# Entry of attention in a new order, and tail and last stage by two tiles, in a four-part transformer block

### What does this kernel compute?

```python
x = x + state_space(ctx_1024, layernorm(x))        # scan over 256 positions, 16 states
x = x + ffn(layernorm(x))                          # below
x = x + einsum(layernorm(x), softmax(energy))      # second attention, energy from ctx_1024 alone
x = x + bit_ffn(layernorm(x))

# ffn: rms norm -> attention (16 heads of 128, 4 key heads, rope, causal) -> + h
#      rms norm -> mixture of 8 experts, best 2 of each row -> + h
# bit_ffn: bit(silu(bit(x, gate)) * bit(x, val), out), 256 -> 1024 -> 256
def bit(x, w, b):
    scale = 127.0 / clip(max(abs(x), axis=-1), 1e-05)
    x_dq = clip(round(x * scale), -128, 127) / scale
    gamma = clip(mean(abs(w)), 1e-05)
    w_dq = clip(round(w / gamma), -1, 1) * gamma
    return x_dq @ w_dq.T + b
```

### What was edited?

In the entry: `wq` is subtracted by head pairs and only after `xn`; the scan's last product goes by halves of the columns, so that the first two batches' rows come first; epsilon is the bias of the root instead of an addition of its own; the norms of tiles 4 to 7 and the remaining `x_hat` come later; the weights' sums of magnitudes (`absolute`) are placed otherwise. In the tail: combining, norms, turning and second attention go by pairs of tiles, with `x_hat` and `x_n` made on ScalarE; quantisation of `x` goes by pairs, four tiles ahead of the loop and the others in it at n = 0 and 2. In the last stage: the rounded hidden rows are turned as float32 with the rounding constant still in them and the constant is subtracted on the way out of PSUM, in place of an instruction of its own (`hq`); the scale is made of three small instructions in place of four (and another for the factor of the output). The last store is split in two.

```diff
 # GpSimd
-            for i, (lo, raw, hi) in enumerate(((wk_lo, wk_s, wk_hi), (wv_lo, wv_s, wv_hi), (wq_lo, wq_s, wq_hi))):
+            for i, (lo, raw, hi) in enumerate(((wk_lo, wk_s, wk_hi), (wv_lo, wv_s, wv_hi))):
                 pool.wait_ge(a_whi, i + 1)
                 pool.tensor_tensor(lo[:], raw[:], hi[:].bitcast(F32), ALU.subtract).then_inc(a_wlo, 1)
+            def low_queries(pairs):
+                for p in pairs:
+                    a, b = 2 * p * HD, 2 * (p + 1) * HD
+                    pool.tensor_tensor(wq_lo[:, :, a:b], wq_s[:, :, a:b], wq_hi[:, :, a:b].bitcast(F32), ALU.subtract).then_inc(a_wlo, 1)
...
-            for i in range(5):
-                turn(0, i)
+            pool.wait_ge(a_whi, 3)
+            pool.wait_ge(a_xn, 2)
+            low_queries((0, 1, 2))
+            turn(0, 0)
+            low_queries((3,))
+            turn(0, 1)
...
 # ScalarE
-                act.activation(sd[:, 4 * c:4 * c + 4], var[:, 4 * c:4 * c + 4], ACT.Sqrt).then_inc(ln_act, 1)
+                spread_of = {"root": mv[:, 4 * c:4 * c + 4, 1], "root_hat": rr[:, 4 * c:4 * c + 4]}[name]
+                act.activation(sd[:, 4 * c:4 * c + 4], spread_of, ACT.Sqrt, bias=eps_s[:]).then_inc(ln_act, 1)
...
-            absolute(0)
             root("root", 0)
             root("root_hat", 0)
-            absolute(1)
+            second_weights()
...
             transposed(0)
+            absolute(0)
             root("root", 1)
             root("root_hat", 1)
+            absolute(1)
             absolute(2)
...
+            for b in range(B):
+                deviation("", b)
+                normalised(x_hat, "", b)
+                if b:
+                    third_input(b - 1)
...
-                act.activation(hid_r[:, k, :], hid_f[:, k, :], ACT.Identity, scale=g_h[:, k, 2:3], bias=round_s[:, 0:1])\
-                    .then_inc(f_hround, 1)
-                act.wait_ge(f_hround, n + 1)
-                act.activation(hq[:, k, :], hid_r[:, k, :], ACT.Identity, bias=round_s[:, 1:2]).then_inc(f_hq, 1)
+                act.activation(hid_r[:, k, :], hid_f[:, k, :], ACT.Identity, scale=s_h[:, k:k + 1], bias=round_s[:, 0:1]).then_inc(f_hround, 1)
...
-                act.activation(hqT[:, k, :, :], ps_b(5).rearrange("p (a t) -> p a t", a=HT), ACT.Copy).then_inc(f_hTs, 1)
+                act.activation(hqT[:, k, :, :], ps[:, 6:8, :].rearrange("p c (a t) -> p (c a) t", t=P), ACT.Identity, bias=round_s[:, 1:2])\
+                    .then_inc(f_hTs, 1)
...
 # TensorE
-                    last = pe.transpose(ps_b(5)[:, i * P:i * P + P], hq[:, k, i * P:i * P + P], ident_b[:])
+                    last = pe.transpose(bank(6 + i // 4, i % 4 * P, i % 4 * P + P), hid_r[:, k, i * P:i * P + P], ident_s[:])
...
 # VectorE, entry
             normed(0, True)
             add_scan(2)
             add_scan(3)
-            x_hats(2, 4)
+            x_low(0)
             dve.wait_ge(dve_m, DVE_M[("x1", 3)])
-            statistics(ln_dve, DVE_N[("stats", 1)] - 1, 4, NT)
-            x_low(0)
-            layernorm(1)
-            for i in range(5):
+            measure_rows(1)
+            rope(0, 0, FIRST_BANK)
+            spread_ratio(1)
+            rope(0, 1, FIRST_BANK)
+            root_inverse(1)
+            for i in (2, 3, 4):
                 rope(0, i, FIRST_BANK)
...
             inverse(0, 0)
+            x_hats(2, NT)
...
 # VectorE, last stage
             for n in range(NT):
                 k = n % 2
                 hidden_product(n, k)
                 scale_hidden(n, k)
-                if n + 2 < NT:
-                    quantise_x(n + 2, k)
+                if n in (0, 2):
+                    quantise_x(n // 2 + 2)
                 if n:
                     add_y(n - 1, 1 - k)
```

More of the change, by code:

```diff
@@ L77 @@
                *[(n, h) for h in range(EH) for n in ("delta", "du")], ("inv1",),
-               *[("y", h, c) for h, c in HC], *[("x1", b) for b in range(B)], ("gam",), ("gam_r",))
-DVE_N = counts(*[(n, c) for c in (0, 1) for n in ("stats", "mean", "var", "rstd", "rstd2", "ratio", "var_hat", "rr")])
+               *[("y", h, c) for c, h in HC], *[("x1", b) for b in range(B)], ("gam",), ("gam_r",))
+DVE_N = counts(("stats", 0), ("mean", 0), ("rstd", 0), ("rstd2", 0), ("ratio", 0), ("rr", 0), ("stats", 1), ("mean", 1),
+               ("rstd", 1), ("rstd2", 1), ("ratio", 1), ("rr", 1))
 ACT_N = counts(*[(n, c) for c in (0, 1) for n in ("root", "root_hat")])
@@ L91 @@
                ("row_sum",), ("lim_sum",), ("used",), ("expert_f",), ("expert",), ("index",), ("over",), ("out",), ("spare",))
[L92 to L96, removed]
+DVE_T = counts(("stats", 0), ("mean", 0), ("rstd", 0), ("shift", 0), ("stats", 1), ("mean", 1), ("rstd", 1), ("shift", 1),
+               ("stats", 2), ("mean", 2), ("rstd", 2), ("shift", 2), ("stats", 3), ("mean", 3), ("x", 0), ("rstd", 3), ("shift", 3),
[3 rows of a table added]
+ACT_T = counts(*[("root", 0), ("x_hat", 0), ("root", 1), ("x_hat", 1), ("x3T", 0), ("root", 2), ("x_hat", 2), ("x3T", 1),
+                 ("root", 3), ("x_hat", 3), ("x3T", 2), ("root2", 0), ("x_n", 0), ("x3T", 3)],
+               *[(n, b) for b in range(1, B) for n in ("root2", "x_n")])
+PE_T = counts(("x3T", 0), ("x3T", 1), ("x", 0), ("x3T", 2), ("x", 1), ("x3T", 3), ("x", 2), ("x", 3))
 POOL_M = counts(("pads",), ("decay",), ("ones",), ("ones_b",), ("tables",), ("blank",), ("rows",), ("norm1",))
@@ L274, in program @@
         x3T = sb("x3T", [P, KD, T], stack=fin)
-        xq_f = sb("xq_f", [P, 2, D], stack=fin)
-        xq = sb("xq", [P, 2, D + P], BF16, stack=fin)
+        xq_f = sb("xq_f", [P, NT, D], stack=fin)
+        xq = sb("xq", [P, NT, D + P], BF16, stack=fin)
         xqT = sb("xqT", [P, 2, KD + 1, P], BF16, stack=fin)
         rest_x = sb("rest_x", [P, 2], stack=fin)
-        x_n = sb("x_n", [P, 2, D], stack=fin)
-        g_x = sb("g_x", [P, 2, 6], stack=fin)
-        g_h = sb("g_h", [P, 2, 6], stack=fin)
+        x_n = sb("x_n", [P, NT, D], stack=fin)
+        shift = sb("shift", [P, NT], stack=fin)
+        m_x = sb("m_x", [P, NT], stack=fin)
+        l_x = sb("l_x", [P, NT], stack=fin)
+        s_x = sb("s_x", [P, NT], stack=fin)
+        u_x = sb("u_x", [P, 2, NT], stack=fin)
+        m_h = sb("m_h", [P, 2], stack=fin)
+        l_h = sb("l_h", [P, 2], stack=fin)
+        s_h = sb("s_h", [P, 2], stack=fin)
+        u_h = sb("u_h", [P, 2], stack=fin)
         gate_f = sb("gate_f", [P, 2, HID], stack=fin)
@@ L417, in _ @@
                     .then_inc(e_back[i], 16)
-            for lo, hi in ((0, 4), (4, 6), (6, NT)):
+            for lo, hi in ((0, 4), (4, 6), (6, NT - 1), (NT - 1, NT)):
                 sp.wait_ge(f_done, hi)
                 sp.dma_start(out[:, lo:hi, :], x_tok[:, lo:hi, :]).then_inc(stored, 16)
-            sp.wait_ge(stored, 3 * 16)
+            sp.wait_ge(stored, 4 * 16)
         @block.gpsimd
@@ L493, in batch @@
                     divide(b + 1, 0)
-            for i in range(5):
-                turn(0, i)
+            pool.wait_ge(a_whi, 3)
[4 more added lines that the diff above has]
+            turn(0, 1)
+            low_queries((4,))
+            turn(0, 2)
+            low_queries((5,))
+            turn(0, 3)
+            low_queries((6, 7))
+            turn(0, 4)
             divide(0, 0)
@@ L528, in _, with pieces @@
                 put_back(n)
[L531 to L534, removed]
+            def pieces(n):
+                scale, rest = s_x[:, n:n + 1], rest_x[:, n % 2:n % 2 + 1]
+                pool.wait_ge(f_xscale, n // 2 + 1)
+                high = xq[:, n, D:D + 96].rearrange("p (g c) -> p g c", c=32)
                 pool.tensor_copy(high[:, :, 0], scale.to_broadcast([P, 3])).then_inc(f_piece, 1)
@@ L544, in _ @@
             for n in range(NT):
-                pieces(n, n % 2)
-                pool.wait_ge(f_norm, n + 1)
+                pieces(n)
+                pool.wait_ge(t_act, ACT_T[("x_n", n // 2)])
                 pool.tensor_tensor(x_tok[:, n, :], x_tok[:, n, :], bias_o[:], ALU.add).then_inc(f_base, 1)
@@ L764, in _, with deviation, normalised, third_input @@
                 act.activation(hid_mT[:, n % 2, :, :], bank(HT_BANK).rearrange("p (f t) -> p f t", f=FT), ACT.Copy).then_inc(e_hTs, 1)
[L767 to L777, removed]
+            def deviation(kind, b):
+                act.wait_ge(t_dve, DVE_T[("mean" + kind, b)])
+                act.activation(sd[:, 2 * b:2 * b + 2], mv[:, 2 * b:2 * b + 2, 1], ACT.Sqrt, bias=eps_s[:]).then_inc(t_act, 1)
+            def normalised(dst, kind, b):
+                act.wait_ge(t_dve, DVE_T[("shift" + kind, b)])
+                for t in (2 * b, 2 * b + 1):
+                    last = act.activation(dst[:, t, :], x_tok[:, t, :], ACT.Identity, scale=rstd[:, t:t + 1], bias=shift[:, t:t + 1])
+                last.then_inc(t_act, 1)
+            def third_input(b):
+                act.wait_ge(t_pe, PE_T[("x3T", b)])
```

(200 more changed lines are left out.)

64 lines of the change are left out of this document (20 added, 44 removed), and 3 rows, old and new, of the table DVE_T.

### What does the profiler show before the change?

One profiled execution on the slowest core, in us unless ns is written; L12 is line 12 of the kernel. 1 busy time (PEld: TensorE's weight loads), 2 busy tenths in 40 slices (PEclk: granted clock), 3 DMA queues, 4 the chain that ended last, 5 costly groups with the idle time before them and its releaser, 6 DMA issues.

```text
span 694.9 us, 8916 instructions
## 1 busy us (share of the span) xinstructions
PE 579.6 (83%) x2865; PEld 404.2 (58%) x2869; DVE 425.7 (61%) x809; ACT 324.0 (47%) x730; POOL 273.0 (39%) x253
## 2 busy tenths in 40 slices
PE   6569999955799999999999997019999999726875
PEld 3245555535687887888688876005666666414342
DVE  4889999998567656946766631402454222167994
ACT  4797777673355145324613563013333333202785
POOL 2028777781454345324533530460244333201220
PEclk9869999996999999999999998559999999958897
DMA  8602988414000010010000089120111111030000
GB/s 309 206 1 87 253 263 218 139 74 181 2 1 1 1 60 0 0 33 27 0 0 0 1 335 390 57 96 25 39 45 46 45 47 46 31 122 0 0 31 31
DMA packets 20463, 56.38 MB, mean 81 GB/s; under 512 B 2792, under 2 KB 12912, under 8 KB 18256
## 3 DMA queue, kind: packets, MB, share of 16 engines
q1 hardware_dynamic: 17840, 48.87, 20.7%
q0 software_dynamic: 2592, 7.11, 3.2%
HBM read 41.21 MB, written 14.76 MB: 81 GB/s over the span
## 4 chain that ended last, share of the span: by engine, by line
PE 49%; issue 15%; DVE 14%; POOL 12%; ACT 7%; DMA 2%; POOLq 0%; SPq 0%; DVEq 0%; ACTq 0%
PE ps L821 45%; POOL probs L478 5%; POOL qT L471 4%; POOL x_rows L507 2%; PE ps L1142 1%; DVE stats L1235 1%; DVE drive L1260 1%; DVE var L1242 1%; DVE g_h L1714 1%; DVE hid_f L1741 1%; POOL kT L471 1%; PE ps L1103 1%; DMA w_all<-y_rows 1%; ACT x_hat L578 1%; ACT hid_r L793 1%
## 5 line engine op out<-in xcount | busy, mean ns | idle before, releaser
L450 POOL TENSOR_TENSOR weighed<-state,c_row 128x1024 f32<-128x1024 f32 x30 | 70.8, 2362 | 57.1 <-DVE state L1311 39.5
L821 PE MATMUL ps<-w_all,x_blk 128*128 (+1 forms) x184 | 85.5, 609 | 0.7 <-ACT x_blk L752 0.7
L478 POOL TENSOR_TENSOR probs<-probs,row_inv 128x256 f32<-128x256 f32 x64 | 52.6, 843 | 76.2 <-DVE row_inv L1413 76.2
L1311 DVE TENSOR_TENSOR_SCAN state<-decay,ps 128x1024 f32<-128x1024 f32 x32 | 73.0, 2285 | 6.2 <-PE ps L821 3.1
L520 POOL DMA_INDIRECT y_rows<-y_blk,goal x23 | 28.3, 1229 | 93.8 <-DVE y_blk L1665 50.3
L684 ACT ACTIVATE probs<-ps,neg_max 128x256 f32<-128x256 f32 (+1 forms) x128 | 52.0, 423 | 26.8 <-DVE neg_max L1408 26.7
L821 PE MATMUL ps<-weighed,ident_s 128*128 128x512 f32 x128 | 61.7, 606 | 1.0 <-DVE weighed L1341 1.0
L821 PE MATMUL ps<-kT,qT 128*128 128x128 f32 (+1 forms) x256 | 57.9, 350 | 2.2 <-POOL qT L471 2.2
L471 POOL TENSOR_TENSOR qT<-rope_a,rope_b 128x512 f32<-128x512 f32 x32 | 40.9, 1278 | 47.9 <-DVE rope_b L1399 47.9
L821 PE MATMUL ps<-wo_s,oT 128*128 128x256 f32 x256 | 57.7, 380 | 0.8 <-ACT oT L711 0.8
L821 PEld LDWEIGHTS ps<-w_all,x_blk 128*128 128x128 f32 x184 | 34.1, 196 | 35.8 <-issue 34.7
(11 more groups left out here) (291 smaller groups left out, 1312.8 us busy)
## 6 DMA issues: line engine op xcount, KB each, us to landing
w_all<-in_experts SPq DMA_DIRECT2D x8, 1536.0 KB, 12.2
c_row<-bc_all SPq DMA_DIRECT2D x16, 512.0 KB, 4.9
x_rows<-blank SPq DMA_DIRECT2D x8, 903.0 KB, 9.1
wq_s<-in_wq SPq DMA_DIRECT2D x1, 2048.0 KB, 10.7
l_raw<-in_gate1T SPq DMA_DIRECT2D x2, 1024.0 KB, 12.3
wo_s<-in_wo SPq DMA_DIRECT2D x1, 2048.0 KB, 7.8
w_all<-y_rows SPq DMA_DIRECT2D x4, 512.0 KB, 5.2
x_rows<-blank SPq DMA_DIRECT2D x8, 129.0 KB, 5.9
```

Source lines behind the costliest of these rows:

```text
L450: pool.tensor_tensor(weighed[:, h, :], state[:, 2 * k + h, :], c_row[:, k, :], ALU.mult)\
L478: last = pool.tensor_tensor(part, part, row_inv[:, p % 2, 2 * q:2 * q + 2].unsqueeze(2).to_broadcast([P, 2, hi - lo]), ALU.mult)
L821: return pe.matmul(dst, lhsT, rhs, start=start, stop=stop, skip_group_check=True)
L1311: dve.tensor_tensor_scan(state[:, 2 * k + h, :], decay[:, h, :, :].rearrange("p b s -> p (b s)"), pair(h), 0.0, ALU.mult, ALU.add).then_in ...
```

### What were the times without the change?

| what | us |
|---|---|
| median of 3 runs (range) | 697.16 (696.41 to 698.85) |
| the profiled execution's own time | 696.74 |
| its span in the trace | 694.9 |
| busy: TensorE, VectorE, ScalarE, GpSimd | 579.6, 425.7, 324.0, 273.0 |
| chain that ended last: TensorE, VectorE, GpSimd, ScalarE, issue | 49%, 14%, 12%, 7%, 15% |

### What happened to the run time?

| | before | after |
|---|---|---|
| median, us (range) | 697.47 (696.41 to 698.85) | 689.35 (688.80 to 691.28) |
| the profiled execution's own time | 696.74 | 689.70 |
| its span | 694.9 | 687.9 |

What follows compares the result with a forecast made beforehand. It took VectorE, held out by GpSimd before `xn`, to bound the entry and VectorE's pace the last stage. Entry 8 us less plus last stage and tail 7 made 15 off 697.2: 682 us, range 677 to 689.

Steps and rivals of the forecast that it cites:

- The pace: Last stage: VectorE sets 5.62 us a tile; after the change TensorE is next at 4.8; 4 us less over seven intervals.
- the last tile: End of the last stage: 1 us less, for ScalarE's pass that is gone.
- The entry: Start of the kernel: 6 us from the dropped addition and moved subtraction, some 3 more from order, about 1 back: 8 less.
- The costs: Entry: remaining `x_hat` ahead of the first batch's loop and subtractions in pieces sharing GpSimd with rope sums, about 1 us back.
- The reading that GpSimd's work holds VectorE out: Entry: the epsilon addition took 6.12 us beside GpSimd's subtraction of `wq`, 0.17 with GpSimd idle; 6 us come off.
- The first gate: Last stage's start, at 641.97 before: about 2 us earlier by pairs, with four tiles for VectorE to quantise before it.
- The strongest way to the other side: Entry holds return 6 and 3 us, tail loses its gain and 2 us more: about 699 us; slower given 0.02.

### Why was the prediction wrong?

**What made the 8 us: the last stage.** From its first gate to the end it took 52.9 us before and 45.9 after, 7.0 less, and with the tail's and last stage's part of the change alone the kernel took 690.16 us (ratio 0.9904, against 0.9887 for all of it). There were three limits close together at about 5.6, 5.4 and 4.7 us a tile: VectorE without a gap, which norms and quantises a tile in every turn; a ring of latencies through ScalarE's two passes over the hidden rows and TensorE; and TensorE's own work. The change takes the quantisation out of most turns, which lifts the first, and one of the two passes, which opens the second. Removing ScalarE's second pass alone left 52.9 us (696.63 us, ratio 0.9998). The whole change with the pass put back took 51.4 us in this stage (695.13 us, ratio 0.9981). Only both together reach TensorE's 4.73 us. So the gain belongs to neither part.

**The pace.** The prediction named VectorE as the limit and TensorE as the next, at 4.8 us a tile. The pace came at 4.73 us. The prediction did not see the ring: with the quantisation moved but the pass kept, the pace was 5.44 us a tile. Its sum took 5 us off the stage, 4 for the pace and 1 for the last tile, where 7.0 came. The term that was too small is the last tile, put at 1 us: from its rounding to its result's addition it went from 6.55 to 4.68 us, 1.9 less, since the pass of 1.16 us was gone and the narrowing matmuls took 1.06 us in place of 1.90, at a higher granted clock, while the turn in float32, at 1.10 us, cost no more than the one in bfloat16 had (1.05). The granted clock from the last gate on was 0.73 of full speed before and 0.94 after; with the pass alone removed the clock stayed low and the same turn took 1.98 us. The seven intervals between gates took 37.6 us before and 33.2 after, 4.4 less where 4 were taken; from the last gate to the end it was 15.3 and 12.7. With the 2 us forecast for the first gate, of which none came (below), the prediction had 7 us for tail and last stage together, and 7.0 came. That this sum met is luck: two terms were too small and one was not there.

**The entry: 8 us forecast, about 1 us kept. This is the step that failed.** The prediction took 9 us off the entry and put all costs there at 1 us. The gain was nearly there at first: TensorE's first head product came 7.3 us earlier. The costs were the term that failed: 6.0 of the 7.3 us were gone 37 us later, when GpSimd made the second `qT` of the loop (1.3 us earlier), and by the kernels' times the entry gave 1.2 us, within the intervals. The reading that GpSimd's work holds VectorE out was right, but the addition of epsilon was only the instruction that stood there. With only the additions removed, the next product of two operands in SBUF took 1.74 us in the addition's place and ended with GpSimd's subtraction at 156.94 us. The prediction used the hold for one instruction and did not look for it in the others that the change puts beside GpSimd's work:

- The scan's product cut into four halves left the fourth half beside the subtraction of `wk`: 2.85 us in place of 0.69. With that subtraction made to wait, the four took 2.50 us in place of 4.67, and the kernel 2.6 us less (ratio 0.9845 to 0.9808). In the changed kernel that cost was already paid when the first head product had 7.3 us of lead.
- The two products of four numbers between the first rope steps took 1.15 and 1.22 us: lead down to 4.8 us. Moved ahead of the first rope step they took 0.16 us each, and the kernel took 685.77 us (ratio 0.9845).
- TensorE's group behind the fourth rope step took 4.83 us in place of 3.33 at a lower granted clock: lead 3.1 us. In the kernel with the products moved it was 3.33 again. Each traced twice, the entry with the held products had 4.83 and 4.97 us, the one with them moved 3.33 and 3.32. That the pauses made by the held products lowered the clock is not shown: with the additions alone removed from the kernel before the group took 4.88 us too, and in the kernel before TensorE was busy for only 0.34 of the 2.80 us ahead of the group and the clock stayed at full speed.
- The six late `x_hat` tiles took 3.02 us in front of the first batch's loop, two of GpSimd's divisions among them: lead 1.8 and then 1.3 us. No run took this away by itself, so that this share is read from the trace alone.

The remaining 1.3 us went at the router, in this profile: 36 matmuls behind a pause of 3.1 us took 7.73 us at a granted clock of 0.50, where they took 6.12 at 0.64 in the profile before. The pause was the same length in both, and the kernel with only the tail's and last stage's part changed, whose entry is the old one, also took 7.73 us here. So this is no effect of the new order that the runs can show.

The Trainium skill, "SBUF — State Buffer", section "SBUF: two separate sides", says that VectorE and GpSimd share a pair of ports under an exclusive lock: of a VectorE operation with two inputs in SBUF, or in a mode that uses both ports, and a GpSimd operation that reads SBUF, the one that starts first has the pair for its whole instruction and the other waits. The rows agree: products of two SBUF tiles waited, the reciprocal (0.18 us) and the rope steps, which read PSUM (0.69 us), did not wait.

**The first gate: 2 us earlier forecast, none came.** It started at 641.97 and 641.99. The prediction argued that VectorE had four tiles to quantise before it. But ScalarE's list puts all four pairs of norms ahead of the first gate, so that the gate waited for the last of them: its `x_n` ended at 640.68, the table load followed. VectorE's busy time in the 30 us before the gate fell only from 24.30 to 23.75 us, though ScalarE had taken over the norming (4.80 to 14.14 us busy).

**The strongest way to the other side** was named rightly, held instructions in the entry, but given as 9 us in one sentence with small odds and not put into the sum. The gains stood at full size, with 1 us against them. What is read of the entry by 1 to 2 us rests on one trace of each kernel.

### What carries over to other kernels?

Where one instruction is seen to wait for GpSimd, list every VectorE instruction that reads two SBUF tiles, and place each where GpSimd rests, before adding up a gain; removing the one that waits only names the next. In a loop over tiles write down each engine's load and also the ring of latencies through them: when two lie within a few per cent (here 5.62 and 5.44 us), a change to one of them measures as little or nothing, and both together as much more than their sum (here, by the ratios, 0.1 us for the pass alone, 1.3 us for all the rest of the change alone, 7.9 us together). Splitting an instruction for earlier first rows also lets a rival in between the pieces.

### What was not expected of the hardware?

The hold depends on operands and not on size: a product of four numbers took 1.22 us beside a GpSimd instruction of 1.30 us, and a single product of 512 columns 2.85 us. It also works the other way: GpSimd's subtraction of `wk` took 2.90 us beside VectorE's product, and 2.38 us in the kernel where it waited for that product and VectorE read PSUM meanwhile.

The same 20 matmuls in the same place took 3.33 or 4.83 us by the granted clock, the same 36 at the router 6.12 or 7.73 us. Single runs of one kernel lay 9.5 us apart (691.1 to 700.6 us with the additions of epsilon removed), so that a gain of 1 us in such a kernel does not stand out in a median of a few runs; a trace shows where it is made and lost, for that one execution.
